# Another order at the start of a convolution and FFN kernel: context first, a bound inside a piece's fp32 products

### What is the reference?

```python
out = lax.conv_general_dilated(x, weight, (1,), [(4, 4)], ..., feature_group_count=4)   # x: (32, 128, 2048), K = 9
h   = out + einsum('nd,od->no', cond, c_weight)[:, :, None] + bias[None, :, None]
y   = einsum('bth,oh->bto', h, W_base) + b_base                                # 2048 x 2048
z   = einsum('bth,erh->bter', h, lora_A[active])                               # 4 experts of rank 8
alpha = softmax(log(prior + EPS) + logits(h), axis=-1)
return x + y + sum_e(alpha_e * SCALING * lora_B_e z_e)
```

### What was edited?

The loads: the context weights (`ctx_w`) go second, and the convolution weights for the tap bound (`cw`) go behind the first fp32 taps. TensorE: the context products come ahead of both first bounds; the bound "q" comes behind piece 0, the bound of sample zero between the two groups of piece 1's fp32 products, and piece 2 is multiplied whole ahead of piece 3. ScalarE sums the context second. ScalarE and VectorE take the scale, split and staging operations around that in another order, on ScalarE step 3's split between the fp16 halves of steps 0 and 1.

```diff
--- before.py
+++ after.py
@@ -277,7 +277,7 @@
         READY = ["c", "q", "s0", "s1", "s2", "w0", "w1", "w2", "s3", "w3", "w4", "ab", "w5", "w6", "w7", "w8", "w9", "z"]
         SUMMED = ["c", "q", "s0", "s1", "s2", "w0", "w1", "w2", "s3", "w3", "w4", "ab", "w5", "w6", "z", "w7", "w8"]
         TAKEN = ["c", "q", "s0", "s1", "s2", "w0", "w1", "s3", "w2", "w3", "w4", "ab", "w5", "w6", "z", "w7", "w8"]
-        SUMS = ["s0a", "s0c", "s0b", "ctx", "s1b", "s1a", "s2a", "s2b", "w0", "w1", "w2", "s3a", "s3b", "w3", "w4", "b", "w5",
+        SUMS = ["s0a", "ctx", "s0c", "s0b", "s1b", "s1a", "s2a", "s2b", "w0", "w1", "w2", "s3a", "s3b", "w3", "w4", "b", "w5",
                 "w6", "w7", "w8", "w9"]
 
         BEFORE_Z = 13
@@ -339,9 +339,9 @@
                 sp.dma_start(T32[:, 2 * i:2 * i + 2, :], tconv[:, 2 * i:2 * i + 2, :]).then_inc(in_T[i], 16)
 
             load_x(0)
-            sp.dma_start(cw_sb[:, :], cw).then_inc(in_cw, 16)
             sp.dma_start(ctx_in[:, :], ctx_w).then_inc(in_ctx, 16)
             load_t(0)
+            sp.dma_start(cw_sb[:, :], cw).then_inc(in_cw, 16)
             load_x(2)
             load_x(1)
             load_t(1)
@@ -536,17 +536,17 @@
 
             sum_x(0)
             high_t(0)
+            sum_ctx()
             sum_x(2)
             sum_x(1)
-            sum_ctx()
+            high_x(2)
             high_t(1)
-            high_x(2)
             sum_x(4)
             sum_x(3)
             high_h(0)
+            high_x(3)
             high_h(1)
             sum_x(5)
-            high_x(3)
             sum_x(6)
             high_x(4)
             high_h(2)
@@ -874,27 +874,27 @@
             for j in range(EA):
                 ins = nc.vector.tensor_scalar(pmask[:, j:j + 1], partf[:, 0:1], float(j), float(RK), ALU.is_equal, ALU.mult)
             ins.then_inc(parts_made, 1)
+            bound_c()
             rows_c()
-            bound_c()
             spread_q()
             scale_c()
-            take_q()
+            leave_ctx()
             undo_c()
             low_t(0)
-            leave_ctx()
+            take_q()
             spread_x("s0")
             scale_x("s0")
             scale_h(0)
+            low_x(2)
             low_t(1)
-            low_x(2)
             stage(0)
+            spread_x("s1")
             stage(1)
-            spread_x("s1")
+            scale_x("s1")
             low_h(0)
-            scale_x("s1")
-            low_h(1)
             scale_h(1)
             low_x(3)
+            low_h(1)
             stage(2)
             spread_x("s2")
             low_x(4)
@@ -1029,19 +1029,19 @@
                 if last:
                     mm.then_inc(conv_done[n], 1)
 
-            def conv_whole(n):
+            def conv_whole(n, gi):
 
                 s, gp = STEP_OF[n], n % 4 // 2
                 pe.wait_ge(in_T[gp], 16)
                 pe.wait_ge(in_x[s], 16)
-                for gi in range(2):
-                    g = 2 * gp + gi
-                    o = C[:, n % 4, :].rearrange("p (r g c) -> p r g c", r=R, g=2)[:, :, gi, :]
-                    x = x_groups(xf[:, n, :])
-                    for j, lo, hi_, w in ((1, 0, 8, 1), (2, 0, 8, 0), (0, 0, 4, 2), (3, 4, 8, 0)):
-                        mm = nc.tensor.matmul(o[:, lo:hi_, :], x[:, gi, j:j + 2 * P - 1:2], T32[:, g, w * P:w * P + (hi_ - lo) * CG],
-                                              start=gi == 0 and j == 1, stop=gi == 1 and j == 3)
-                mm.then_inc(conv_done[n], 1)
+                g = 2 * gp + gi
+                o = C[:, n % 4, :].rearrange("p (r g c) -> p r g c", r=R, g=2)[:, :, gi, :]
+                x = x_groups(xf[:, n, :])
+                for j, lo, hi_, w in ((1, 0, 8, 1), (2, 0, 8, 0), (0, 0, 4, 2), (3, 4, 8, 0)):
+                    mm = nc.tensor.matmul(o[:, lo:hi_, :], x[:, gi, j:j + 2 * P - 1:2], T32[:, g, w * P:w * P + (hi_ - lo) * CG],
+                                          start=gi == 0 and j == 1, stop=gi == 1 and j == 3)
+                if gi == 1:
+                    mm.then_inc(conv_done[n], 1)
 
             begun = {}
 
@@ -1143,17 +1143,19 @@
                 for t in range(NT):
                     nc.tensor.transpose(Q[:, t * P:(t + 1) * P], zcat[:, t, :], ident[:, :]).then_inc(z_turned, 1)
 
+            context()
             bound("c")
+            conv_whole(0, 0)
+            conv_whole(0, 1)
             bound("q")
-            context()
-            conv_whole(0)
+            conv_whole(1, 0)
             bound("s0")
-            conv_whole(1)
+            conv_whole(1, 1)
+            conv(2)
             conv_part(3, "high")
             conv_part(3, "taps")
             bound("s1")
             conv_part(3, "rest")
-            conv(2, taps_last=True)
             conv(4)
             conv_part(5, "high")
             conv_part(5, "taps")
```

### What did one profiled run look like?

The page is one execution under the profiler, slowest core; times in us unless marked ns, Lnnn a source line. Parts: engine busy times, 40 slices in busy tenths (PEclk is TensorE's granted clock), DMA queues, the critical chain, the costliest instruction groups (busy, mean ns, idle before and its releaser), DMA issues.

```text
span 225.1 us, 4106 instructions; the slowest of 8 cores (222.4 to 225.1 us)
## 1 busy us (share of the span) xinstructions
PE 212.0 (94%) x1601; PEld 143.1 (64%) x1601; DVE 139.3 (62%) x384; ACT 112.2 (50%) x134; POOL 16.9 (7%) x25
## 2 busy tenths in 40 slices
PE   0797979999999999999999999999999999999994
PEld 0686969989999889996444444444444444444683
DVE  4569879999999873674525499681458056621411
ACT  3388699999899970700310392573078009000000
POOL 3100005883000000000000000000000000000000
PEclk9999999999999999999999999999999999999999
DMA  5986999682956006050051565397431010101010
GB/s 116 257 283 183 288 319 326 241 264 101 331 212 237 0 3 200 36 189 0 0 186 64 173 175 198 96 304 294 147 140 49 0 49 1 47 3 47 20 50 26
DMA packets 9476, 31.83 MB, mean 141 GB/s; under 512 B 1360, under 2 KB 1872, under 8 KB 7312
## 3 DMA queue, kind: packets, MB, share of 16 engines
q1 hardware_dynamic: 9216, 30.47, 41.5%
q0 software_dynamic: 240, 1.09, 1.7%
HBM read 27.36 MB, written 4.19 MB: 140 GB/s over the span
## 4 chain that ended last, share of the span: by engine, by line
PE 86%; DMA 9%; DVE 1%; issue 1%; SPq 1%; ACT 0%; DVEq 0%
PE Y L1103 25%; PE Y L1107 25%; PE Y L1122 25%; PE C L1026 7%; DMA raw<-wt 5%; DMA xf<-xc 4%; PE C L1132 2%; PE C L1042 1%; PE Z L1077 1%; DVE xh L673 1%; SPq L321 1%; PE Z L1079 1%; ACT junk L456 0%; DVE h L691 0%; DVE btT L642 0%
## 5 line engine op out<-in xcount | busy, mean ns | idle before, releaser
L1103 PE MATMUL Y<-h,W 128*128 128x256 f16 (+1 forms) x352 | 104.7, 321 | 0.0
L1107 PE MATMUL Y<-h,W 128*128 128x256 f16 (+1 forms) x352 | 104.7, 320 | 0.0
L494 ACT ACTIVATE W<-raw,ws 128x1024 f16<-128x1024 f32 x32 | 35.4, 1137 | 50.2 <-DVE ws L636 50.2
L1122 PE MATMUL Y<-h,W 128*128 128x256 f16 (+1 forms) x352 | 59.1, 321 | 0.0
L1122 PEld LDWEIGHTS Y<-h,W 128*128 128x128 f16 x352 | 34.1, 98 | 21.0
L1103 PEld LDWEIGHTS Y<-h,W 128*128 128x128 f16 x352 | 34.3, 98 | 20.6
L729 DVE SCALAR_TENSOR_TENSOR xres<-Y,yinv,xres 128x128 f32<-128x128 f32 x64 | 18.7, 345 | 46.4 <-PE Y L1122 45.9
L1107 PEld LDWEIGHTS Y<-h,W 128*128 128x128 f16 x352 | 34.3, 98 | 19.9
L713 DVE SCALAR_TENSOR_TENSOR W<-raw,ws,W 128x1024 f16<-128x1024 f32 x32 | 40.0, 1279 | 7.0 <-ACT W L494 6.9
L456 ACT ACTIVATE junk<-raw 128x2048 bf16<-128x2048 f32 x16 | 30.4, 1897 | 10.3 <-DMA raw<-wt 10.3
L1026 PE MATMUL C<-T,xh 128*128 128x256 f16 (+1 forms) x336 | 29.0, 246 | 1.5 <-DVE xh L673 0.8
(11 more groups left out here) (125 smaller groups left out, 129.3 us busy)
## 6 DMA issues: line engine op xcount, KB each, us to landing
raw<-wt SPq DMA_DIRECT2D x16, 1024.0 KB, 7.0
xres<-xr SPq DMA_DIRECT2D x16, 256.0 KB, 4.6
out<-xres SPq DMA_DIRECT2D x15, 256.0 KB, 3.2
xf<-xc SPq DMA_DIRECT2D x7, 516.0 KB, 11.3
T<-tconv SPq DMA_DIRECT2D x2, 384.0 KB, 7.9
xf<-xc SPq DMA_DIRECT2D x2, 258.0 KB, 6.1
out<-xres SPq DMA_DIRECT2D x2, 128.0 KB, 1.7
cw_sb<-cw SPq DMA_DIRECT2D x1, 144.0 KB, 3.0
```

What stands on the lines that cost most here:

```text
L494: nc.scalar.activation(w_half(W16[:, b % WS, 0, :], half), w_half(raw[:, b % RAW, :], half), ACT.Copy, scale=ws[:, b:b + 1]).then_inc(w_hi, 1)
L1103: nc.tensor.matmul(o, w0, hh, start=kb == 0, stop=False)
L1107: nc.tensor.matmul(o, w1, hh, start=False, stop=False)
L1122: my = nc.tensor.matmul(o, W16[:, b % WS, 0, kb * P:(kb + 1) * P], hl, start=False, stop=kb == KB - 1)
```

### What were the times without the change?

| | before |
|---|---|
| median of 3 runs | 226.93 us |
| the profiled execution | 226.94 us, span 225.1 us (cores 222.4 to 225.1) |
| TensorE busy | 212.0 us (94%) |
| VectorE busy | 139.3 us (62%) |
| ScalarE busy | 112.2 us (50%) |
| DMA, mean over the span | 141 GB/s |
| chain of waits, by engine | PE 86%, DMA 9%, DVE 1%, issue 1% |
| granted TensorE clock | 1.0 on every core |

### What was expected?

It took TensorE as the bound nearly everywhere, busy 212.0 of 225.1 us, with the change acting ahead of 34 us. Minus 0.4 for the earlier issue plus 0.7 for later splits gave about plus 0.3: 227.2 us, range 225.6 to 228.5.

### Faster or slower?

The kernel now needs 1.3% more time.

The changed kernel takes 230.17 us (median of 4 runs, 229.72 to 230.66) against 226.84 us before (226.22 to 227.95): the medians are 3.3 us apart. The ratio of the runs compared is 1.013, with a 95% interval of 1.0094 to 1.0166, so the kernel is slower, by between 0.9% and 1.7%. The profiled execution took 230.39 us, with a span of 228.5 us on its slowest core, core 2; the cores lie between 226.4 and 228.5 us, before between 222.4 and 225.1 us. Runs in which the cores of one die were disturbed are left out of this comparison; on the second chip, used for the experiments, nearly every run of every kernel has one die behind the other, so the medians there are over all runs.

What follows compares the result with a forecast made beforehand.

Steps and rivals of the forecast that it cites:

- an earlier issue of the first weight block: At the end of the early fp32 products: the first weight load issues 0.3 to 0.4 us sooner, counted as minus 0.4.
- later splits: On ScalarE and VectorE behind sample one's later bound: delayed splits eat 0.84 us of slack and some tenths, plus 0.7 us.
- The tap weights would land near 7.9 us: Convolution weights behind the fp32 taps land near 7.9 us instead of 4.19; tap scale near 10.3, after 2.39 us.
- Half of piece 1's fp32 products would go ahead of sample zero's bound: On TensorE: sample zero's sums end near 13.9, the second fp32 group runs 14.5 to 16.0, weight issue gains 0.3 to 0.4 us.
- The earlier weight block would shorten ScalarE's wait at 27.62 us: ScalarE's wait for the first weight block ends at 27.62 us; an earlier issue was to move that.
- Sample one's bound would move to about 21 us: On TensorE: the bound stands behind five products instead of two, moving from 19.29 to about 21 us, delaying the next splits.
- 0.84 us of slack: TensorE's wait behind the first weight block until 32.48 us, which the later splits might use up.
- The rival of the prediction: Weights land by 7 us, fp32 products end near 15, three later waits shrink: 225.5 us; chance 0.22 of over 0.5% faster.

Runs made afterwards that it cites:

- the first half alone: Kernel before with both loads' new places, context products first, bound q behind piece 0, context sum second, VectorE's first eight operations reordered: 235.07 us against 233.78.

### Why was the prediction wrong?

The prediction gave 227.2 us (225.6 to 228.5): an earlier issue of the first weight block for minus 0.4 us and later splits for plus 0.7. Measured were 230.17 us against 226.84 before, plus 3.3.

The main cause is that sample one's bound, on which the scale of its fp16 pieces depends, came 4.6 us later on the median core (23.6 us in place of 19.0), and that the rest moved with it: TensorE passed the first weight bound at 35.1 us in place of 30.5. Both halves of the change delay it, and on five of eight cores the clock does too. This was taken apart on a second chip, by the mean span of cores 4 to 7, whose clock varied least there. With the new loads and first products alone (context first, tap weights behind the fp32 taps) it grew by 2.1 us; with the bound between piece 1's groups, the new order of pieces 2 and 3 and the new order of the splits alone by 2.2 us; with both by 3.8 us.

- **The tap weights would land near 7.9 us and the tap scale would come near 10.3.** Right in direction, short by 0.7 to 0.9 us: VectorE's first pass over the weights began at 8.83 us and the scale came at 10.99. The Trainium skill's "DMA: Bandwidth & Descriptors" (section "Queues, rings and completion order") says that each DMA engine consumes descriptors in ring order. The traces fit this: VectorE's first pass over the weights began between 4.1 and 4.8 us with their load in second place, and between 8.2 and 8.8 in fourth.
- **Half of piece 1's fp32 products would go ahead of sample zero's bound, the second half would start near 14.5 us and end near 16.0, and the first weight block would be issued 0.3 to 0.4 us earlier.** This step failed, with the wrong sign. The second half started at 15.71 and ended at 17.29, and the issue came 1.0 us later (17.82 against 16.85; 1.2 us on the median core). ScalarE's sums ended at 14.80, not at 13.9, and VectorE had them ready at 15.3; TensorE's list reached the bound later still, at 15.68. Two terms of that list were missing. The half piece ahead of the bound takes 1.45 us, and the first sixteen fp32 matmuls took 4.96 us in place of 4.06 (median core 5.0 against 4.2). The list holds the bound as much as the sums do. With the tap weights loaded one place earlier their bound came at 6.9 us and sample zero's still at 15.0, without a wait for the sums, though the fp32 taps then landed later. With all of piece 1 behind the bound and the tap weights late, TensorE waited 0.9 to 1.4 us for the sums and it came at 14.8; the changed kernel on that chip had it at 14.8 as well.
- **The earlier weight block would shorten ScalarE's wait at 27.62 us.** That wait of 2.02 us did go, but nothing was won by it: ScalarE came to the block only at 30.87, without a wait, after 3.64 us idle until sample one's scale was there.
- **Sample one's bound would move to about 21 us, behind five products.** The mechanism was named and its size was missed: it came at 24.29 us on the slowest core, 5.0 us late. Of these 2.4 are sample zero's delay (15.68 against 13.31), 1.0 is the new order between the two bounds (6.96 us apart in place of 5.98, on the cores whose clock held), and 1.65 are the clock (8.61 us apart in place of 6.96). The time grew by 3.3 us and not by 5.0, as 1.75 us came back further on, mostly two waits of 0.64 and 0.84 us of which no other core of before had the first and one other had the second in full.
- **"Plus 0.7 for the later splits."** This term was mis-sized most. With TensorE's order of pieces 2 and 3 alone put back, the two waits of 1.04 and 0.48 us for step 3's parts were gone and the mean span of cores 4 to 7 fell by 1.65 us. The prediction had set the later splits against 0.84 us of slack behind a late weight block, but the median core of before had no such slack: five of its eight cores did not wait there at all, and one for 0.24 us.
- **The granted clock was in no term.** TensorE's waits of 1.02 and 0.85 us, 17.3 to 18.3 and 19.1 to 20.0, were followed by a fall to about half (the lower of the two levels, 1.2 and 2.4 GHz) on five of eight cores, which cost 1.66 us there (4.47 against 2.81 us for 32 matmuls). With these two waits filled with products that nothing reads, no core fell in two profiles, and the time was 1.2 us below that of the changed kernel beside it (the mean span of cores 4 to 7 by 0.8 us). The Trainium skill's "TensorE: Matmul & The Clock Gate" (Part 1, "What's actually happening") says that the array is throttled by default and that activity releases it. By that rule filling a wait keeps the clock, and the trace agrees.

The two waits ahead of the fall belong to the second half of the change: the kernel with the first half alone does not have them, and with TensorE's order of pieces 2 and 3 put back they stay. In the trace the first of them ends with the split of the second half of the taps, which ScalarE now makes behind its split of step 2. ScalarE had stood idle for 1.47 us just before, where the old order makes that split. No run puts this order back alone, so what it is worth is not shown.

The rival of the prediction, 225.5 us with all of sample zero's chain in place, needed weights that land by 7 us and fp32 products that end near 15. With the tap weights loaded third their bound came at 6.9 us, but the products ended at 16.6.

What stays open: the share of the clock in the 3.3 us of the first chip (the filled kernel ran on the second only), how the second half's cost divides between the bound's place and the order of the splits, and why five cores fell with the piece order put back but three, on the same chip, with the changed order.

### What carries over to other kernels?

Read a late bound as two chains, the sums that feed it and the place in the list of the engine that issues it, and look at both before moving one: a bound behind half a piece of fp32 work (1.45 us) came at 13.7 us with early data and at 14.8 with late data (13.0 before, on another chip). Work taken ahead of a bound does not shorten a stage when the next sample's splits hang on that bound; here five products ahead of it in place of two brought 1.5 us of new waits behind it. Count slack on the median core, not on the one core that happens to be slowest: of the waits of 0.64 and 0.84 us on the profiled core, five of the other seven had neither. Where TensorE waits twice with little work between, look at the granted clock behind the waits on every core.

### What was not expected of the hardware?

The clock fell behind waits of 1.02 and 0.85 us with 0.83 us of work between them, and on some cores only: five of eight on one chip, three of eight on the other, none where the waits were filled. The kernel before has a wait of 1.65 us ahead of sample one's bound on core 5 and no fall behind it.

The sixteen fp32 matmuls of the first piece took 3.8 to 4.9 us before and 4.6 to 5.5 us after, where TensorE sat idle for 1.2 to 2.3 us ahead of them; the sixteen of the second piece took 2.91 or 2.92 us before, on every core. The granted clock stands at 1.00 in all these rows, so ahead of 16 us it does not tell how fast the array ran; the durations do. In the traces the first of these matmuls start 426 ns apart and the later ones of the same size 216 ns apart. The step from one to the other comes near 11.6 us before (core 5) and 13.6 us after (core 2), where TensorE had worked without a long pause since 7.13 and since 9.34 us. So the upper level came about 2 us later and cost 0.9 us, the difference of 4.96 and 4.06. That the new idle stretch ahead of the products is the cause is argued, as no run fills it.
